# Class products in float32 column groups, a changed order around the first query panel, and the last rows loaded in four pieces

## The chip, the cores and the metric

The kernel runs on the 8 cores of one Trainium2 chip. Each core takes 4 of the 32 images; nothing is exchanged between cores. The metric is the device time in microseconds of the slowest core, and lower is better. A core has five engines with their own instruction streams: TensorE (PE in the profile, its weight loads PEld), VectorE (DVE), ScalarE (ACT), GpSimd (POOL) and SyncE (SP, which here only issues DMAs). They wait for each other on semaphores.

## The reference

A token kernel makes 128 rows of 1024 numbers per image; one class row is put in front; then attention with rotary positions, and a linear layer with binary weights, each behind a layer norm and with a residual:

```
K = sum over n of W'[c, h, n] * exp(dt_Lambda[h, n] * pos)        # h: 128 rows, pos: 1024
h = concat([cls_tok, real(K)], axis=1)                            # 129 tokens
h = h + attention(layernorm(h), wq, wk, wv, wo)                   # 32 heads of 32, 8 key and value heads
h = h + layernorm(h) @ (sum over k of alphas[k] * bases[k]).T
...
q = q * cos + rotate_half(q) * sin                                # the same for k
scores = q @ k.T / sqrt(32), causal
out = softmax(scores) @ v @ wo.T
```

The class token is the same for all images and stands at position 0. The kernel computes its key and value once and works with the differences of the other keys and values from them.

## The kernel before

The program has two parts, which flow into each other on each engine: `prelude` (the token stage) and `transformer`.

The token stage runs 16 steps of 8 rows each (`STEPS`). In a step DVE (L676, L677, L680) and POOL (L416, L417) make products, TensorE multiplies them (L718), ACT evicts the result from PSUM (L493), and SP stores it to `x_tok` in HBM (L336). Between steps TensorE also makes the binary layer's weights (L698). From `x_tok` the rows of all images come back in four quarters of 4 steps, 128 rows each (`load_rows`, L92 to L99). The first two quarters and the class row are normalised within the token stage: tile 0 is the class row, tiles 1 and 2 the quarters 0 and 1. For each, ACT sums and squares (L507 to L518), POOL makes the power -1/2 (L404), ACT applies it (L522, L524), TensorE turns the tile in 8 transposes (L737), ACT rounds the turned tile to the high part (L487, `high_parts`), and DVE subtracts that from the original to get the low part (L663, `low_parts`). When each of these comes is set by `START`, `SQUARE`, `NORM`, `RSTD`, `TURN_AFTER`, `HIGH_AFTER` and `LOW_AFTER` (L110 to L114). Quarters 2 and 3 are loaded into `xn` and normalised by the transformer's steps `ns` (statistics on DVE, power on POOL, L1043) and `n` (L1197); `x` turns them (L1355), with ACT's high part in L1118 and DVE's low part in L1254. In what follows, tile 2 and tile 3 are these two, `x(2)` and `x(3)`, as in the list of steps; the token stage's tile 2, quarter 1, is called its last tile, and tile 1 is quarter 0.

A product of full precision is three matmuls in the type float32r: high by high, high by low, low by high (`three`, L1317 to L1323). So each weight panel of 256 columns also has a high part, made by ACT (L533 for panels 0 and 1, L1114 after that), and a low part (key panel: DVE L682; value panel: POOL L422; later ones: DVE L1240, the last ones POOL L1053). Panel 0 is the value's, 1 the key's, 2 to 5 the query's. Two stage buffers take the panels from HBM in turn; the load of panel n waits until n - 1 low parts are made (L1006).

All engines walk one list of steps written by hand (`schedule`, L758). Its beginning is what the change touches:

```
s = [("ns", 2), ("n", 2), ("ns", 3), ("ck",), ("kp", 0), ("n", 3)] + x(2) + [("kp", 1)] + x(3) + [("split", 2)]
s += [("cv",), ("ckt",), ("cvt",), ("low", 2), ("k", 0), ("split", 3), ("k", 1), ("q", 0), ("low", 3), ("q", 1)]
```

Here `kp` is the part of a key block that needs quarters 0 and 1 only (24 matmuls), `k` the other part of it, `q` a query block (24 matmuls of 512 columns), `split` ACT's high part and `low` the low part of a panel. `ck` and `cv` are the key and the value of the class row: the class column broadcast to 128 columns, times the panel, as three products (24 matmuls, L1362). DVE copies the result to SBUF (L1284) and TensorE turns it back to columns (`ckt`, `cvt`, L1367). Panel n stays in its stage buffer until its low part is made. DVE's order in this stretch: last step (L680), low part of the key panel, `low_parts(1)` for quarter 0, then in `("ns", 2)` the statistics, then `low_parts(2)` for quarter 1. POOL makes the value panel's low part behind the key panel's, then clears the zero columns of the probability buffers `pr` (L1036), and then comes to the powers of the norms.

## Time and profile before

| | |
|---|---|
| median of 3 runs | 313.7 us (313.21 to 314.3) |
| the profiled execution | 312.5 us, its slowest core (3) spans 310.6 us |
| spans of the 8 cores | 305.8 to 310.6 us |
| busy in core 3's span | PE 263.6 us (85%), PEld 238.0 (77%), DVE 206.9 (67%), ACT 163.7 (53%), POOL 151.9 (49%) |
| DMA | 37.66 MB, mean 121 GB/s |

All rows come from the profiled execution. Times within it count from the start of a core's span, and each core has its own. Busy shares are averages over stages of different kinds: a chain and the waits in one stretch tell what a change there is worth. "Idle before" in square brackets behind a row is the time its engine stood still ahead of it, and who ended that.

### The profile page before, as it was taken

The page shows a single profiled execution, that of the slowest core. Times are in us where ns is not written, and L with a number is a line of the kernel's source. Part 1 is how long each engine was busy: PE and PEld are TensorE (multiplying, and loading weights), DVE is VectorE, ACT ScalarE, POOL GpSimd, SP SyncE. Part 2 cuts the span into 40 slices and gives each one's busy share as a digit, 9 for nine tenths or more (in the row PEclk, how much of TensorE's full clock was granted, in tenths as well). Part 3 has the DMA queues.
Part 4 walks back from the last instruction along what each step waited for, and adds up shares of the span by engine and source line. Part 5 has one row for each costly group of instructions (what it writes and reads, how often), then busy time and mean ns, then how long its engine had stood idle before and what let it go on. Part 6 is the DMA issues. An engine that isn't in the chain of part 4 may idle for free.

```text
span 310.6 us, 7669 instructions; the slowest of 8 cores (305.8 to 310.6 us)
## 1 busy us (share of the span) xinstructions
PE 263.6 (85%) x3084; PEld 238.0 (77%) x3084; DVE 206.9 (67%) x373; ACT 163.7 (53%) x446; POOL 151.9 (49%) x127
## 2 busy tenths in 40 slices
PE   0086537877599999999899889999999999999996
PEld 0086437767599988998786577887887899999996
DVE  1999978779964843565949898986897685321111
ACT  2899813487716040036787788877987633300000
POOL 3568999889640375850586449100110178650000
PEclk9998757897989999999999999999999999999999
DMA  7958989746553563401233012300000003411111
GB/s 178 308 159 307 340 280 277 242 162 182 146 188 152 161 247 135 137 0 28 110 135 137 0 22 117 137 2 0 3 3 0 2 16 133 174 39 51 49 38 53
DMA packets 17203, 37.66 MB, mean 121 GB/s; under 512 B 9840, under 2 KB 12432, under 8 KB 13840
## 3 DMA queue, kind: packets, MB, share of 16 engines
q1 hardware_dynamic: 15872, 28.76, 28.7%
q0 software_dynamic: 1152, 8.39, 8.2%
q8 instruction: 25, 0.41, 0.5%
q14 instruction: 10, 0.08, 0.1%
q10 hardware_dynamic: 144, 0.02, 0.1%
HBM read 24.57 MB, written 8.40 MB: 106 GB/s over the span
## 4 chain that ended last, share of the span: by engine, by line
PE 69%; DVE 11%; POOL 8%; issue 6%; ACT 4%; DMA 2%; DVEq 0%; ACTq 0%; POOLq 0%
PE pI L1321 35%; PE pS L1321 17%; PE pT L1426 4%; PE pW L718 3%; PE pS L1415 2%; PE pO L1443 2%; POOL work L416 2%; POOL work L417 2%; ACT pr L1142 2%; DMA logdt<-in_log_dt 2%; PE pW L698 2%; POOL C L385 2%; PE pI L1355 1%; PE pI L1389 1%; DVE work L680 1%
## 5 line engine op out<-in xcount | busy, mean ns | idle before, releaser
L1142 ACT ACTIVATE pr<-pr,top 128x128 f32<-128x128 f32 x128 | 49.5, 393 | 24.4 <-DVE top L1267 24.4
L698 PE MATMUL pW<-pick,base 128*128 128x32 bf16 x768 | 21.0, 180 | 23.1 <-POOL pick L367 16.7
L1321 PE MATMUL pI<-w,th 128*128 128x256 f32 x208 | 39.2, 288 | 1.3 <-DVE x L1306 1.2
L698 PEld LDWEIGHTS pW<-pick,base 128*128 128x128 bf16 x768 | 20.2, 99 | 23.6 <-POOL pick L367 16.8
L718 PE MATMUL pW<-work 128*64 128x64 f32 x512 | 22.9, 258 | 14.3 <-DVE work L680 8.3
L1306 DVE TENSOR_TENSOR x<-pI,x 128x256 f32<-128x256 f32 x37 | 15.4, 419 | 28.7 <-PE pI L1321 28.7
L1321 PEld LDWEIGHTS pI<-w,th 128*128 128x128 f32 x208 | 32.3, 191 | 2.7 <-DVE x L1306 1.6
L718 PEld LDWEIGHTS pW<-work 128*64 128x64 f32 x512 | 21.1, 170 | 15.9 <-issue 12.8
L1094 POOL TENSOR_TENSOR rs<-rs,rope 128x512 f32<-128x512 f32 x9 | 15.5, 1723 | 32.6 <-DVE rs L1208 19.2
L1321 PE MATMUL pI<-w,tl 128*128 128x256 f32 x104 | 29.4, 282 | 0.0
L1321 PE MATMUL pI<-wh,th 128*128 128x256 f32 x96 | 28.3, 295 | 0.0
L1154 ACT ACTIVATE pt<-pT 128x512 f32<-128x512 f32 x32 | 18.9, 590 | 16.1 <-PE pT L1426 12.9
L1321 PE MATMUL pI<-wh,tl 128*128 128x256 f32 x96 | 27.2, 283 | 0.0
L1321 PE MATMUL pI<-wl,th 128*128 128x256 f32 x96 | 27.1, 283 | 0.0
L1142 ACT ACTIVATION_READ_ACCUMULATOR pr<-pr,top 128x1 f32 x128 | 24.6, 192 | 0.0
L1267 DVE TENSOR_REDUCE top<-pr 128x4 f32<-128x516 f32 x32 | 22.1, 691 | 1.1
L1263 DVE TENSOR_TENSOR pr<-pS,mask 128x512 f32<-128x512 f32 x32 | 21.6, 674 | 1.6 <-PE pS L1415 1.5
L1426 PE MATMUL pT<-ident,pr 128*128 128x128 f32 x128 | 19.8, 277 | 3.1 <-ACT pt L1154 3.0
L1083 POOL COPY last_tokens<-rec 128x512 f32<-128x512 f32 x8 | 6.8, 853 | 30.7 <-DVE rec L1275 30.7
L1321 PEld LDWEIGHTS pI<-wh,th 128*128 128x128 f32 x96 | 18.3, 191 | 3.4 <-issue 3.4
L1321 PE MATMUL pI<-th,w 128*128 128x512 f32 x64 | 20.8, 396 | 0.0
L1321 PEld LDWEIGHTS pI<-w,tl 128*128 128x128 f32 x104 | 19.9, 191 | 0.0
(245 smaller groups left out, 770.5 us busy)
## 6 DMA issues: line engine op xcount, KB each, us to landing
stage<-in_panels SPq DMA_DIRECT2D x10, 1024.0 KB, 5.3
base<-in_bases POOLq DMA_DIRECT2D x8, 1024.0 KB, 9.4
wf<-wfs SPq DMA_DIRECT2D x4, 1024.0 KB, 7.1
stage<-wf SPq DMA_DIRECT2D x4, 1024.0 KB, 4.9
x<-x_tok SPq DMA_DIRECT2D x4, 512.0 KB, 8.4
out_tokens<-x SPq DMA_DIRECT2D x16, 128.0 KB, 1.9
x_tok<-xk SPq DMA_DIRECT2D x10, 128.0 KB, 3.6
wfs<-x_tok SPq DMA_DIRECT2D x2, 512.0 KB, 5.0
```

The source lines that it names most:

```text
L385: G_.tensor_tensor(t[:], t[:], mpart("C"), ALU.mult).then_inc(scaled, 1)
L698: last = nc.tensor.matmul(pW[n % 2 if n < LATE else 1][:, i, OB * b:OB * (b + 1)], base[n % NBASE][:, b, P * i:P * (i + 1)], pick[:, NPART ...
L718: last = nc.tensor.matmul(pK[i % 2][64 * r:64 * r + NB * NA, q * NBT:(q + 1) * NBT], G[u][:, h * NB * NA:(h + 1) * NB * NA], b[u][:, h * N ...
L1083: nc.gpsimd.tensor_copy(recb.rearrange("p (m j d) -> p m j d", m=4, j=4), rec[u % 2][:].rearrange("p (j m) -> p m j", m=4).unsqueeze(3) .b ...
L1094: nc.gpsimd.tensor_tensor(both(rs[r % 2][:]), both(rs[r % 2][:]), sin, ALU.mult).then_inc(sin_done, 1)
L1142: last = nc.scalar.activation(v, v, ACT.Exp, scale=-1.0, bias=top[par][:, 4 * j + m:4 * j + m + 1], accum_out=sums[par][:, 4 * j + m:4 * j ...
L1154: nc.scalar.activation(pt[j][:], pT[:], ACT.Copy).then_inc(pt_copied, 1)
L1263: V_.tensor_tensor(v, four(pS[j]), mask[:].unsqueeze(1).broadcast_to([P, 4, T]), ALU.add).then_inc(masked, 1)
L1267: V_.tensor_reduce(tops(top[par], j), with_zero(pr[par], j), AX.X, ALU.min).then_inc(top_ready, 1)
L1306: V_.tensor_tensor(res, bank[:, 0:PW], res, ALU.add).then_inc(item_taken, 1)
L1321: last = nc.tensor.matmul(out, lhs(a, i), rhs(b, i), start=(i == blocks.start and k == 0), stop=(i == blocks.stop - 1 and k == 2))
L1426: last = nc.tensor.transpose(pT[:, m * T:(m + 1) * T], pr[u % 2][:, c:c + T], ident[:])
```

## The change

- `ck` and `cv` are made from the unsplit class column and the unsplit panel in float32. The eight blocks of 128 rows are eight matmuls of 128x32 by 256 columns; the results go to four groups of 32 PSUM partitions, two blocks to each. They stand at the head of the list of steps, and need no high or low part. ACT copies the sums to SBUF.
- `ckt` and `cvt` add the four groups up by products with a column of 1/32 (`share`); for the value one more product of 128x128 by 256 columns spreads the row to all partitions. They come behind `x(3)`, in PSUM banks of their own.
- The class tile's high and low parts in the token stage become one copy of a column of each block (`c32`). `low_parts(0)` goes.
- On DVE `low_parts(1)` comes ahead of the key panel's low part, and `low_parts(2)` ahead of the statistics of tile 2. The value panel's low part goes from POOL to DVE, behind that of panel 2.
- The split of panel 2 on ACT stays behind tile 3. Panels 2 and 3 are loaded into the probability buffers as soon as the token stage's last tile is turned. Panel 4's load waits for the value panel's low part. POOL clears `pr`'s columns behind panel 3's low part.
- ACT applies the norm of the last tile in the token stage after step 14 instead of 13.
- Steps 12 to 14 of the last quarter were loaded together and step 15 alone. Now each is loaded alone; the first of these loads is issued within step 13, and waits for the store of step 12.

```diff
-    SQUARE, NORM, RSTD = 1, 2, 5
+    SQUARE, NORM, RSTD = 1, (2, 2, 3), 5
...
     HIGH_AFTER = (8, 12, STEPS - 1)
-    LOW_AFTER = 11
...
-                    load_rows(sp, mem, io, steps if q == 2 else steps[:-1], mem["xn"][q - 2], mem["rows_loaded"][q - 2])
+                    load_rows(sp, mem, io, steps, mem["xn"][q - 2], mem["rows_loaded"][q - 2])
+
+            def load_last_rows(i):
+                step = STEPS - QUARTER + i
+                load_rows(sp, mem, io, range(step, step + 1), mem["xn"][1], mem["rows_loaded"][1])
...
+                if i == STEPS - QUARTER + 1:
+                    load_last_rows(0)
...
-            load_quarter(3)
+            for i in range(1, QUARTER - 1):
+                load_last_rows(i)
...
+            G_.memset(mem["share"][:], 1.0 / CW).then_inc(mem["share_ready"], 1)
...
-
-            pool.wait_ge(mem["split_high"], 2)
-            pool.wait_ge(key_low, 1)
-            G_.tensor_tensor(mem["w0"][:, 1].rearrange("p i n -> p (i n)"), mem["stage"][0][:],
-                             mem["w0"][:, 0].rearrange("p i n -> p (i n)").bitcast(F32),
-                             ALU.subtract).then_inc(mem["split_low"], 2)
...
+                    if t == 0:
+                        nc.scalar.activation(mem["c32"][:, 4 * half:4 * half + 4],
+                                             pX[half][:, 0:4 * CW].rearrange("p (i c) -> p i c", i=4)[:, :, 0],
+                                             ACT.Copy).then_inc(high_ready, 1)
+                        continue
...
-                for t in after(i, NORM):
+                for t in (t for t, first in enumerate(START) if first + NORM[t] == i):
...
-                if i == LOW_AFTER:
-                    low_parts(0)
...
+            low_parts(1)
             dve.wait_ge(mem["split_high"], 1)
             V.tensor_tensor(mem["w1"][:, 1].rearrange("p i n -> p (i n)"), mem["stage"][1][:],
                             mem["w1"][:, 0].rearrange("p i n -> p (i n)").bitcast(F32),
                             ALU.subtract).then_inc(key_low, 1)
-            low_parts(1)
...
-                        need(pe, low_ready, 2 * (t - 1) + half + 1)
+                        if t == 1:
+                            pe.wait_ge(high_ready, half + 1)
+                        elif t == 2:
+                            pe.wait_ge(low_ready, half + 1)
...
-    s = [("ns", 2), ("n", 2), ("ns", 3), ("ck",), ("kp", 0), ("n", 3)] + x(2) + [("kp", 1)] + x(3) + [("split", 2)]
-    s += [("cv",), ("ckt",), ("cvt",), ("low", 2), ("k", 0), ("split", 3), ("k", 1), ("q", 0), ("low", 3), ("q", 1)]
+    s = [("cv",), ("ck",), ("kp", 0), ("ns", 2), ("n", 2), ("ns", 3), ("n", 3)] + x(2) + [("kp", 1)] + x(3)
+    s += [("cvt",), ("ckt",), ("split", 2), ("low", 2), ("low", 0), ("k", 0), ("split", 3), ("k", 1), ("q", 0), ("low", 3), ("q", 1)]
     s += [("split", 4), ("q", 2), ("low", 4), ("q", 3), ("v", 0), ("v", 1)]
...
+            if step[0] in ("cvt", "ckt"):
+
+                bank[step], before[step] = (6 if step[0] == "cvt" else 7), None
+                continue
...
+        stage_of = lambda n: pr[n - K_PANEL - 1][:, 0:IC * PW] if n in (K_PANEL + 1, K_PANEL + 2) else stage[n % 2][:]
...
-        vrow, krow = mem["last_tokens"][:, 0:KVW], mem["last_tokens"][:, KVW:2 * KVW]
+        vrow, krow = pt[2][:, 0:KVW], pt[2][:, KVW:2 * KVW]
...
-        item_banks = pI + pS
+        item_banks = pI + pS + [pT, pO]
...
-                sp.wait_ge(split_low, n - 1)
+                if n == K_PANEL + 1:
+
+                    sp.wait_ge(mem["rows_turned"], 6)
+                elif n == K_PANEL + 3:
+                    sp.wait_ge(value_low, 1)
+                    sp.wait_ge(class_ready, 1)
+                elif n == K_PANEL + 4:
+                    sp.wait_ge(mem["key_panel_low"], 1)
+                    sp.wait_ge(class_ready, 2)
+                elif n > K_PANEL + 4:
+                    sp.wait_ge(split_low, n - 3)
...
-                sp.dma_start(stage[n % 2][:], src).then_inc(panel_loaded[n % 2], 16)
+                sp.dma_start(stage_of(n), src).then_inc(arrival(n)[0], 16)
...
-            for k in range(XK):
-                pool.wait_ge(mem["tok_stored"][k], 16 * len(range(k, STEPS, XK)))
-            pool.wait_ge(mem["rows_turned"], 6)
-            for t in pr:
-                nc.gpsimd.memset(t[:].rearrange("p (n k) -> p n k", k=TZ)[:, :, T:TZ], 0.0).then_inc(zeros_ready, 1)
...
+                if step == ("low", K_PANEL + 2):
+                    pool.wait_ge(split_low, 2)
+                    for k in range(XK):
+                        pool.wait_ge(mem["tok_stored"][k], 16 * len(range(k, STEPS, XK)))
+                    pool.wait_ge(mem["rows_turned"], 6)
+                    for t in pr:
+                        nc.gpsimd.memset(t[:].rearrange("p (n k) -> p n k", k=TZ)[:, :, T:TZ], 0.0).then_inc(zeros_ready, 1)
...
+                elif kind in ("cv", "ck"):
+                    bank = item_banks[6 if kind == "cv" else 7]
+                    act.wait_ge(class_ready, 1 if kind == "cv" else 2)
+                    nc.scalar.activation((vrow if kind == "cv" else krow)[:], bank[:, 0:KVW], ACT.Copy).then_inc(class_copied, 1)
...
+                    if u == 0:
+                        act.wait_ge(item_taken, ITEM["v", NB - 1] + 1)
...
-                    dve.wait_ge(mem["rows_loaded"][tile - 2], 16 if tile == 2 else 32)
+                    dve.wait_ge(mem["rows_loaded"][tile - 2], 16 if tile == 2 else 16 * QUARTER)
...
-                    statistics(step)
                     if step == ("ns", 2):
                         mem["low_of_last_rows"]()
+                    statistics(step)
...
+                    if panel == V_PANEL:
+
+                        dve.wait_ge(split_high, 2)
+                        V_.tensor_tensor(wl[0].rearrange("p i n -> p (i n)"), stage[0][:],
+                                         wh[0].rearrange("p i n -> p (i n)").bitcast(F32), ALU.subtract).then_inc(value_low, 1)
+                        continue
                     dve.wait_ge(split_high, panel + 1)
-                    if panel == 2:
-                        dve.wait_ge(split_low, 2)
...
-                    if kind in ("cv", "ck"):
-                        dve.wait_ge(mem["tok_stored"][(STEPS - 1) % XK], 16 * len(range((STEPS - 1) % XK, STEPS, XK)))
-                        V_.tensor_copy((vrow if kind == "cv" else krow)[:], bank[:, 0:KVW]).then_inc(item_taken, 1)
-                    elif kind in ("cvt", "ckt"):
-                        src = bank[:, 0:2 * P].rearrange("p (k t) -> p k t", k=2)[:, :, 0]
+                    if kind in ("cvt", "ckt"):
+                        src = bank[:, 0:4].rearrange("p (k t) -> p k t", k=2)[:, :, 0]
                         if kind == "ckt":
                             V_.tensor_scalar(kcls[:], src, ROOT_SCALE, None, ALU.mult).then_inc(item_taken, 1)
                         else:
+                            V_.tensor_copy(vrow[:], bank[:, KVW:2 * KVW])
                             V_.tensor_copy(vcol[:], src).then_inc(item_taken, 1)
...
-                        pe.wait_ge(split_low, panel + 1)
+                        pe.wait_ge(*((value_low, 1) if panel == V_PANEL else (split_low, panel - 1)))
...
-                elif kind in ("cv", "ck"):
-
-                    if kind == "ck":
-                        pe.wait_ge(mem["early_low"], 2)
-                        pe.wait_ge(mem["tokens_evicted"], STEPS)
-                    last = three(bank[:, 0:KVW], lambda k, i: C[k][:, i, 0:1].broadcast_to([P, P]), lambda k, i: W[k][:, i, :])
                 elif kind in ("cvt", "ckt"):
-                    pe.wait_ge(item_taken, ITEM[kind[:2],] + 1)
+                    pe.wait_ge(mem["share_ready"], 1)
+                    pe.wait_ge(class_copied, 1 if kind == "cvt" else 2)
                     row = vrow if kind == "cvt" else krow
                     for kb in range(2):
-                        last = nc.tensor.transpose(bank[:, P * kb:P * (kb + 1)], row[:, P * kb:P * (kb + 1)], ident[:])
+                        last = nc.tensor.matmul(bank[:, 2 * kb:2 * kb + 2], row[:, P * kb:P * (kb + 1)],
+                                                mem["share"][:].broadcast_to([P, 2]), start=True, stop=True)
+                    if kind == "cvt":
+                        last = nc.tensor.matmul(bank[:, KVW:2 * KVW], mem["share"][:].broadcast_to([P, P]), row[:],
+                                                start=True, stop=True)
...
                 elif kind == "k":
+                    pe.wait_ge(item_taken, ITEM["x", 3, 1] + 1)
                     last = key_part(step[1], KEY_PARTS[1])
...
                     pe.wait_ge(mem["key_panel_low"], 1)
-                    pe.wait_ge(mem["early_low"], 6)
+                    pe.wait_ge(mem["early_low"], 4)
+                    pe.wait_ge(mem["tokens_evicted"], STEPS)
                     key_part(step[1], KEY_PARTS[0])
+                elif kind in ("cv", "ck"):
+                    raw = V_PANEL if kind == "cv" else K_PANEL
+                    bank = item_banks[6 + raw]
+                    pe.wait_ge(mem["class_column_ready"], 2)
+                    pe.wait_ge(panel_loaded[raw], 16)
+                    for i in range(IC):
+                        rows = slice(CW * (i % 4), CW * (i % 4) + CW)
+                        last = nc.tensor.matmul(bank[rows, 0:KVW], mem["c32"][:, i:i + 1].broadcast_to([P, CW]),
+                                                stage[raw][:, PW * i:PW * (i + 1)], start=(i < 4), stop=(i >= 4))
+                    last.then_inc(class_ready, 1)
```

Left out are the semaphores' declarations, the renumbered waits on `split_low`, and the places that read a panel through `stage_of`.

## Rows read from the trace of the kernel before

**Rows 1.** Core 3's page, the chain that ended last: shares of the span by engine.

```profile
PE 69%; DVE 11%; POOL 8%; issue 6%; ACT 4%; DMA 2%; DVEq 0%; ACTq 0%; POOLq 0%
```

**Rows 2.** The chain in order of time, core 3: start us, us, what.

```profile
80.45 0.69 DVE work L680
...
84.08 1.92 PE pW L737 x8
86.00 3.52 PE pI L1321 x24
89.52 2.88 PE pS L1321 x24
...
100.86 5.75 PE pS L1321 x48
```

**Rows 3.** Timeline of core 3: start us, us, engine, line, operation, tiles, shapes, count.

```profile
100.61 0.36 PE L1321 MATMUL pS<-th,w 128*128 128x256 f32 x1
```

**Rows 4.** The list of cores: span and granted clock.

```profile
core 3: 310.6 us, clock 0.956
...
core 5: 309.4 us, clock 0.961
```

**Rows 5.** The chain in order of time, core 5.

```profile
80.71 0.69 DVE work L680
...
84.35 1.16 PE pW L737 x8
...
99.56 5.75 PE pS L1321 x48
```

**Rows 6.** Windows, core 3: length, busy of PE, PEld, DVE, ACT, POOL; PEclk; DMA.

```profile
84.00:85.00 1.00, 0.92 (x5) 0.95 (x6) 1.00 (x2) 0.00 (x0) 1.00 (x1) 0.55 0.87 197
...
87.00:88.00 1.00, 1.00 (x9) 1.00 (x8) 0.36 (x1) 0.00 (x0) 1.00 (x2) 0.74 0.45 90
```

**Rows 7.** Timeline of core 3, DVE and ACT, 81 to 85 us.

```profile
81.06 2.28 DVE L682 TENSOR_TENSOR w<-stage,w 128x2048 fp32r<-128x2048 f32 x1
...
81.64 1.24 ACT L524 ACTIVATE wfs<-wfs,p_bias,p_rstd 128x1024 f32<-128x1024 f32 x1
...
83.25 1.28 DVE L663 TENSOR_TENSOR tl<-pW,th 128x512 fp32r<-128x512 f32 x2
```

**Rows 8.** Timelines: tile 3's norm, turns and low parts on core 3, then core 6's statistics.

```profile
90.33 1.29 DVE L1180 BATCH_NORM_STATS2 stats<-xn 128x6 f32<-128x512 f32 x2 [0.81 <-DMA xn<-x_tok]
...
92.71 0.81 DVE L1197 TENSOR_SCALAR xn<-xn,mv,rstd 128x1024 f32<-128x1024 f32 x1 [0.32 <-POOL rstd L1043]
...
95.99 1.03 PE L1355 MATMUL pI<-ident,xn 128*128 128x128 f32 x8
...
97.86 0.68 DVE L1254 TENSOR_TENSOR tl<-pI,th 128x512 fp32r<-128x512 f32 x1
...
92.01 1.29 DVE L1180 BATCH_NORM_STATS2 stats<-xn 128x6 f32<-128x512 f32 x2 [3.15 <-DMA xn<-x_tok]
```

**Rows 9.** The chain, core 3: attention products of a unit, and one class output.

```profile
163.83 1.00 PE pO L1443 x8
...
174.08 0.98 PE pI L1389 x4
```

**Rows 10.** Timeline of core 3: SP's panel load, DVE's first query rotation, fourth panel's low part.

```profile
103.51 0.33 SPq L1009 DMA_DIRECT2D stage<-in_panels  x1
...
112.11 0.69 DVE L1207 TENSOR_TENSOR QT<-pI,rope 128x512 f32<-128x512 f32 x1 [3.44 <-PE pI L1321]
...
124.23 2.27 DVE L1240 TENSOR_TENSOR w<-stage,w 128x2048 fp32r<-128x2048 f32 x1
```

**Rows 11.** Timeline of SP's queue, core 3: loads of the last quarter's rows.

```profile
85.29 0.80 SPq L99 DMA_DIRECT2D xn<-x_tok  x2
```

**Rows 12.** Timelines of POOL: the power in the token stage's last norm, cores 6 and 3.

```profile
80.05 2.41 POOL L404 TENSOR_TENSOR p_rstd<-p_var,minus_half 128x1 f32<-128x1 f32 x1 [0.99 <-ACT p_var L518]
...
80.73 0.55 POOL L404 TENSOR_TENSOR p_rstd<-p_var,minus_half 128x1 f32<-128x1 f32 x1 [0.39 <-ACT p_var L518]
```

36 lines of the change are left out of this document (21 added, 15 removed).

## The prediction

> **What bounds the kernel now.** I read the shares of the chain that ended last first: TensorE holds 69% of it, DVE 11%, POOL 8% [rows 1]. The chain in order of time then says where the others come in. What I need of it lies between 80 and 107 us; five of its rows stand in [rows 2]. DVE finishes the last step of the token stage at 81.14 us (80.45 + 0.69); I call this moment E. Then come, on DVE, the low part of the key panel and that of tile 1, and on TensorE the turns of the last tile of the token stage (1.92), the class key product (3.52), the first key part (2.88), tile 2's turns, the second key part, tile 3's turns, the class value product, as long as a key part, a DVE copy and two pairs of turns, and from there TensorE works nearly without a pause. The first matmul of the remaining key parts starts at 100.61 [rows 3]; I call this T. From T to the end the core needs 310.6 - 100.61 = 210.0 us.
>
> The list of cores [rows 4] gives 310.6 us for core 3, the slowest, and 309.4 for core 5. In the chain of core 5 [rows 5] the last step ends at 81.40 (80.71 + 0.69), T lies 1.30 us ahead of core 3's (99.56 against 100.86 in the chains), and the span is 1.2 shorter. So the stretch after T is a constant, and a core's time is E, plus T - E, plus 210. T - E is 19.5 on core 3 and 17.9 on core 5. Why they differ is in the granted clock: on core 3 it is 0.55 from 84 to 85 us, the lower of its two levels (1.2 GHz) but for the first moments, and 0.74 from 87 to 88, so that it is back at 2.4 GHz near 87.5 [rows 6]. TensorE had been idle, waiting for DVE, ahead of the fall. The last tile's turns take 1.92 us on core 3 and 1.16 on core 5.
>
> **The change, part by part, on core 3's clock.** Every edit that can move the end lies between E and T. I lay the new order out engine by engine.
>
> DVE, from 81.15. The low part of tile 1 now stands ahead of the key panel's: 1.28 us [rows 7], to 82.4; the key panel's 2.28, to 84.7; the low part of the last tile, now ahead of the statistics, 1.28, to 86.05. Then statistics, POOL's power and the norm of tile 2. In the trace that bundle takes from 90.33 to 93.52 for tile 3 (92.71 + 0.81), 3.2 us [rows 8]; tile 2 had waited longer, for POOL, which was busy with the value panel's low part. That wait goes, since the value panel's low part is DVE's now. So tile 2 is normalised at 89.3 and tile 3 at 92.5, if its rows are there.
>
> TensorE. The last tile's turns waited for DVE's low part. They now need only the norm on ACT, which ends at 82.88 (81.64 + 1.24) [rows 7], and so start at 82.95 instead of 84.08. With the clock full, as I take it, they last 1.16, to 84.1. Then the class products: 48 matmuls go, and 16 in float32 come, each 128x32 by 256 columns, four column groups at a time. The trace has two neighbours [rows 9]: the four attention products of a unit, also 128x32 and in four groups, take 1.00 us with 512 columns; the class output's pair, 256 columns in one group, takes 0.98. Four sets of half the columns are 4 x 0.50 = 2.0 us; without any overlap 16 x 0.49 = 7.8 us. I take 2.0, since the form is that of the first row, and keep 7.8 as the other end. They end at 86.1, as does the last low part on DVE (86.05). The first key part runs 86.15 to 89.0; tile 2's turns start at 89.35 (0.3 us of waiting for the norm); the second key part from 90.2 to 93.1; tile 3's turns at 93.1. From the start of those turns to the end of DVE's low parts the trace needs 98.54 - 95.99 = 2.55 us (97.86 + 0.68) [rows 8]. Nothing stands between any more but two small products with the averaging column, so the new T is 93.1 + 2.55 + 0.1 = 95.75. Before, 24 matmuls, a copy and two pairs of turns stood there.
>
> The small products: four of two columns and one of 256. The wide one is half of the pair's 0.98, and I give the four narrow ones as much together; 1.0 us, ending near 95.0, under the 1.7 us in which ACT and DVE split tile 3. Uncovered they would cost that 1.0.
>
> Gain on core 3: 100.61 - 95.75 = 4.85 us. Of it 1.1 is the earlier start of the turns, 0.8 the clock there, 1.5 at the class key product (3.52 to 2.0), less 0.35 of new waiting, and 1.8 behind tile 3.
>
> Things put at nothing, with their cover. (a) DVE gets the value panel's low part, 2.28 us, behind the first query panel's. Ahead of the first query's rotation it was idle 3.44 us [rows 10]. The value split takes 2.28 of them; with the class copies, which now come in the same stretch, I estimate DVE free near T + 9.6 and the first query ready at T + 11.2 to 11.5, so 1.6 us are left. If that cover is gone it costs up to 2.3. (b) Panel 4's load waits for this split, so its issue goes from T + 2.9 (103.51) to T + 5.6; its low part is made only at 124.23, T + 23.6 [rows 10]. At 5 to 6 us for the load and 2 for ACT's split, 10 us are left. x's loads queue behind it in SP, and are used much later. (c) Panels 2 and 3 go into the probability buffers, at once behind the last turns; they were issued when POOL was through, some 3 us later. (d) SP stops in step 13 for the store of step 12, before it sends step 14's. But ACT evicts step 14 earlier, by about the 1.24 us of the norm that stood ahead of it [rows 7], so a hold of under 1.2 us costs nothing, and more delays the last rows by the excess. (e) Two ACT copies of the class rows wait for the products with nothing due behind them until tile 2's turns. (f) A memset of one column goes ahead of POOL's first loads, and the chain begins elsewhere. (g) The low part of the class column leaves DVE in a stretch where the chain runs over POOL.
>
> The last rows: the statistics of tile 3 waited 0.81 us for them on core 3 (90.33), 3.15 us on core 6 (92.01) [rows 8]. The two loads were issued from 85.29 on, when the last store had landed [rows 11]. Now only 128 KB follow the last store. I take them there by 89.3; at the old 90.33 it would be 93.5 instead of 93.1 for the turns, 0.4 us more.
>
> On core 6 another wait stands ahead: POOL's power took 2.41 us beside DVE's key split, against 0.55 on core 3 [rows 12]. With the shorter low parts first, one operand of which is in PSUM, it should be 0.55 and core 6 gains as core 3 does. The Trainium skill (GPSIMD Engine Reference, section Specifications) says that POOL's path to SBUF is shared with DVE, with contention when DVE has two SBUF inputs; the trace agrees with 2.41 against 0.55, and by that rule the value panel's split, now on DVE, would hold POOL's work if there were any; POOL has none until the first key is rotated.
>
> Sum. Core 5 has the latest E: 81.40 + 14.6 = 96.0, + 210 = 306.0; core 3 gives 305.75. The span of the slowest goes from 310.6 to 306.0, and the profiled execution from 312.5 to 307.9. The median of the runs shown is 313.7, 1.2 above the profiled one, so 313.7 - 4.6 = 309.1 us.
>
> **Rivals.** First, the clock. If it falls on the slowest core as it did on core 3, the turns take 1.92 and the products run at half speed until some 87.6: 2.7 us there do the work of 1.35, the products end at 88.25, and T is 97.6. The gain is 3.0, the time 310.7. For it: the fall on core 3 [rows 6]. Against: TensorE had stood idle up to 84.08, and the turns now fill the last 1.1 us of that.
>
> Second, the four transfers do not bring the rows earlier, and two panel loads of 1 MB, 5 us each, directly behind them hold them up by 1.5 to 3 us. Tile 3's turns then start at 95.0 to 96.5, and the time is 310.7 to 312.2, centre 311.5. For it: core 6's wait of 3.15. Against: on core 3 the loads had little beside them and were still 5.0 us under way (85.29 to 90.33), so most of it is not bandwidth.
>
> Third, DVE has no room behind T: its low part delays the first query, 309.1 + 2.3 = 311.4. Against: 3.44 us idle in [rows 10].
>
> Fourth, on the other side: the column groups do not overlap. The products last 7.8 us, end at 91.95, and T comes at 101.25 on core 3 and 101.5 on core 5: a span of 311.5, time 314.6, and 316.3 if the clock is at half for the first of them. It turns slower than before once the sixteen take over 7 us. Against it is the 1.00 us of four such products with twice the columns [rows 9], four times the rate of a pair in one group.
>
> Fifth, they overlap only in part, say as three of four groups: 2.6 us instead of 2.0, time 309.7. The Trainium skill (TensorE: Matmul & The Clock Gate, section Measured speedup vs the span model) has 2.38 for three column groups and 3.07 for four row groups; 7.8 / 3.07 gives an estimate of 2.55 us. The row speaks against that rule: one after the other these four would need 8 x 0.49 = 3.9 us, and they take 1.00.
>
> **How the numbers follow.** Forecast 309.1: 0.60, own range 308.3 to 310.0. Clock 310.7: 0.15. Rows 311.5: 0.08. DVE 311.4: 0.05. No overlap 314.6 and more: 0.05. Partial overlap 309.7: 0.05. The 0.02 left is something outside this stretch. The range from 308.0 to 311.6 leaves out the fourth rival, half of the second, and a little below. 0.3% of 313.7, 0.9 us, is about what a measurement can tell from no change: the cases below 312.8 hold 0.93, and I take 0.04 off for two of them at once (a low clock and late rows): faster 0.89, within 0.05, slower 0.06.
>
> **What the changed profile would show.** Turns of the last tile 1.8 us after DVE's last step; the sixteen products in 2.0 us; no wait on POOL's power of more than 0.6; tile 3's statistics not waiting for rows; T at E + 14.6; 210.0 us from T to the end; DVE idle ahead of the first query's rotation. I am wrong if the clock is at half between E + 2 and E + 6 on the slowest core, if T is later, or if the 210 grows.

## The result, and the profile after

| | before | changed |
|---|---|---|
| median, lowest to highest | 313.51 us (311.9 to 314.83, 6 runs) | 309.53 us (308.81 to 311.48, 6 runs) |
| profiled execution | 312.5 us | 311.48 us |
| spans of the 8 cores in it, their mean | 305.8 to 310.6, 308.6 us | 301.7 to 309.6, 304.6 us |

The ratio is 0.9883, 95% interval 0.9859 to 0.9906: faster by 4.0 us, where 309.1 us and a gain of 4.6 were forecast. Two later comparisons gave less, 0.9927 and 0.9930 (below), with medians of 312.14 and 312.18: outside the range of the forecast (308.0 to 311.6). So the first six runs were on the good side, and it was luck that their median came within 0.4 us of the forecast. Each run lists the span of every core. Over the three sets of the changed kernel (26 runs) and the later ones of before (69) the mean core went from 309.85 to 306.04 us, by 3.8; the slowest of eight, which is what counts, went on average from 312.2 to 309.5, by 2.7 (standard error 0.3). Executions in a second, slower state (one die over 1% longer at a lower clock, or the time over 1.5% above the fastest of the same kernel) are left out of these means, 4 of 30 and 4 of 73; with all of them below 330 us the slowest falls by 2.6. One core varies by 1.8 us around the mean before (standard deviation) and by 2.4 after. That difference is the main thing to learn here, and the cores' own traces show it.

The page of the slowest core, 7: the span, busy time of the engines, and the chain's shares.

```profile
span 309.6 us, 7655 instructions; the slowest of 8 cores (301.7 to 309.6 us)
PE 261.6 (84%) x3074; PEld 234.5 (76%) x3074; DVE 208.5 (67%) x371; ACT 164.3 (53%) x448; POOL 147.4 (48%) x127
...
PE 65%; DVE 10%; DMA 8%; POOL 7%; ACT 5%; issue 4%; SPq 0%; DVEq 0%; ACTq 0%; POOLq 0%
```

The profiled execution itself, with 309.6 us on its slowest core and 311.48 us in all, is far from the 306.0 and 307.9 that the prediction had for it. Against [rows 1] DMA has come into the chain, from 2% to 8%, and TensorE's share is 65% instead of 69%. So core 7 is no example of what was forecast. Core 4 is. Its timeline of DVE has E = 78.45 + 0.69 = 79.14, and then its chain in order of time (start us, us, what):

```profile
78.45 0.69 DVE L683 TENSOR_TENSOR work<-pG,work 128x512 f32<-128x512 f32 x1
79.06 1.28 DVE L668 TENSOR_TENSOR tl<-pW,th 128x512 fp32r<-128x512 f32 x2
80.26 2.28 DVE L686 TENSOR_TENSOR w<-stage,w 128x2048 fp32r<-128x2048 f32 x1
82.46 1.28 DVE L668 TENSOR_TENSOR tl<-pW,th 128x512 fp32r<-128x512 f32 x2
```

```profile
80.73 1.09 PE pW L743 x8
81.82 1.00 PE pT L1452 x16
82.82 0.86 PE pO L1452 x16
...
83.84 3.11 PE pS L1361 x24
...
90.92 0.47 PE pS L1395 x4
...
93.47 5.98 PE pS L1361 x48
```

These answer to [rows 2, 5]. The turns start at E + 1.6, the class products take 1.86 us (two rows of L1452), the first key part starts at E + 4.7 and T is E + 14.33 (93.47). From T to the end of its span of 303.5 it is 210.0. All the steps of the sum are there, and the sum (14.6) was 0.3 too high.

Core 7, in the same execution, has E = 79.50 and T = 97.93, 18.43 later. Its chain:

```profile
80.85 4.58 DMA x_tok<-xk
...
85.93 5.13 DMA xn<-x_tok
91.08 1.30 DVE stats L1218 x2
...
93.46 0.82 DVE xn L1235
...
94.33 0.66 PE pS L1395 x4
```

```profile
82.14 0.36 SPq L338 DMA_DIRECT2D x_tok<-last_tokens  x1
```

```profile
94.33 0.66 PE L1395 MATMUL pS<-ident,xn 128*128 128x128 f32 x4 [2.60 <-DVE xn L1235]
```

The store in the chain is step 14's and takes 4.58 us. The last step's store (the second fence, SP's timeline) is sent at 82.14 and lands at 85.88, and its load follows at 85.93 and takes 5.13. Tile 3's statistics start at 91.08 after a wait of 3.37, where [rows 8] had 0.81 and, on core 6, 3.15. TensorE then stands still (the third fence, its timeline). The windows of core 7 show the price (columns as in [rows 6]):

```profile
92.00:93.00 1.00, 0.00 (x0) 0.00 (x0) 0.73 (x3) 0.00 (x0) 0.12 (x1) 1.00 1.14 287
...
95.00:96.00 1.00, 1.00 (x7) 1.00 (x6) 0.82 (x2) 0.84 (x2) 0.00 (x0) 0.50 1.03 434
...
100.00:101.00 1.00, 1.00 (x6) 1.00 (x6) 1.00 (x2) 0.00 (x0) 0.00 (x0) 0.50 0.00 0
101.00:102.00 1.00, 1.00 (x8) 1.00 (x6) 1.00 (x1) 0.00 (x0) 0.00 (x0) 0.59 0.00 0
```

After the idle time the granted clock is 0.50, the lower level, through the class sums and on into the key parts, and the stretch from T to the end, 210.0 on core 4, is 211.7 here. TensorE idles 2.60 us ahead of tile 3's turns (94.33); the clock costs 2.7 more: from those turns to T 3.60 instead of core 4's 2.55, and 1.7 behind T.

The eight cores of before, of this execution and of the two repeats, by the same reading (E, T and the powers of the token stage in each core's timeline):

| | turns - E | T - E, mean | lowest | highest | cores at 15.0 or less |
|---|---|---|---|---|---|
| before | 3.28 | 19.08 | 17.92 | 20.80 | 0 of 8 |
| changed, profiled | 1.99 | 15.22 | 14.31 | 18.43 | 5 of 8 |
| changed, first repeat | 2.30 | 15.64 | 14.45 | 17.35 | 2 of 8 |
| changed, second repeat | 3.08 | 16.85 | 14.31 | 20.43 | 2 of 8 |

E did not move (mean 79.4 us before, 79.6 over the 24 cores after), nor did the stretch from T to the end (210.1 and 210.2), so the gain lies between E and T. I call a core clean when POOL's power took 0.55 us on it, its clock did not fall ahead of T, and it hardly waited for rows: T - E is then 17.92 before and 14.31 after.

### The profile page after: what moved, and what is told of

Same layout as the page of the kernel before. It is cut to its first block, busy times and chain, and to the rows that moved or that the text cites. A ratio compares the mean times of both kernels' runs of the same rounds, so it can differ in the third digit from the quotient of the medians.

```text
span 309.6 us, 7655 instructions; the slowest of 8 cores (301.7 to 309.6 us)
## 1 busy us (share of the span) xinstructions
PE 261.6 (84%) x3074; PEld 234.5 (76%) x3074; DVE 208.5 (67%) x371; ACT 164.3 (53%) x448; POOL 147.4 (48%) x127
## 4 chain that ended last, share of the span: by engine, by line
PE 65%; DVE 10%; DMA 8%; POOL 7%; ACT 5%; issue 4%; SPq 0%; DVEq 0%; ACTq 0%; POOLq 0%
PE pI L1361 34%; PE pS L1361 15%; PE pT L1477 4%; DMA x_tok<-xk 3%; PE pS L1466 2%; PE pO L1494 2%; PE pW L721 2%; ACT pr L1178 2%; POOL work L422 2%; DMA logdt<-in_log_dt 2%; DMA xn<-x_tok 2%; DMA wfs<-x_tok 2%; POOL C L391 2%; POOL work L423 1%; PE pI L1395 1%
## 5 line engine op out<-in xcount | busy, mean ns | idle before, releaser
L1346 DVE TENSOR_TENSOR x<-pI,x 128x256 f32<-128x256 f32 x37 | 15.4, 419 | 28.7 <-PE pI L1361 28.7
L721 PE MATMUL pW<-work 128*64 128x64 f32 x512 | 21.8, 249 | 14.9 <-DVE work L683 7.9
L721 PEld LDWEIGHTS pW<-work 128*64 128x64 f32 x512 | 19.9, 162 | 16.5 <-issue 13.4
L1126 POOL TENSOR_TENSOR rs<-rs,rope 128x512 f32<-128x512 f32 x9 | 15.5, 1724 | 30.8 <-DVE rs L1246 19.1
L1068 POOL TENSOR_TENSOR rstd<-mv,minus_half 128x1 f32<-128x1 f32 (+1 forms) x7 | 3.8, 548 | 37.3 <-DVE mv L1223 37.3
L1361 PE MATMUL pI<-th,w 128*128 128x512 f32 x64 | 20.8, 396 | 0.0
```

What stands on the lines that cost most here:

```text
L721: last = nc.tensor.matmul(pK[i % 2][64 * r:64 * r + NB * NA, q * NBT:(q + 1) * NBT], G[u][:, h * NB * NA:(h + 1) * NB * NA], b[u][:, h * N ...
L1126: nc.gpsimd.tensor_tensor(both(rs[r % 2][:]), both(rs[r % 2][:]), sin, ALU.mult).then_inc(sin_done, 1)
L1346: V_.tensor_tensor(res, bank[:, 0:PW], res, ALU.add).then_inc(item_taken, 1)
L1361: last = nc.tensor.matmul(out, lhs(a, i), rhs(b, i), start=(i == blocks.start and k == 0), stop=(i == blocks.stop - 1 and k == 2))
```

## The experiments

T - E below is the mean of the eight cores of a profiled execution. Where the timed runs of a kernel give more, I take from them the mean core and the mean of the slowest core. The mean of the slowest of eight moved by 2.3 us between the three sets of the changed kernel (307.9, 309.7, 310.1) and by 0.5 between three of before, so a ratio alone tells little here.

**The changed kernel again**, for its spread.

> The changed kernel once more, as the base for the runs beside it. Seven of eight cores had T at E + 14.3 to 15.5, one at E + 18.4 behind rows that came 3.4 us late. If late rows strike one or another core in each run, the time stays 0.988 of before, about 309.5 us, and the profile again has at least one core whose tile 3 statistics wait over 1.5 us. If that core was a single event, it comes to 0.985, the forecast.

312.14 us (12 runs) against 313.89; ratio 0.9927 (0.9896 to 0.9957). Mean core 306.3, slowest 309.7. T - E 15.64, the highest 17.35 on core 5, which waited 2.40 us for tile 3's rows. All eight cores waited for them, by 0.4 to 2.4, four of them by over 1.5. The time is above both that were expected.

**One group instead of four** for the class products (share 1/128).

```diff
-    last = nc.tensor.matmul(bank[rows, 0:KVW], mem["c32"][:, i:i + 1].broadcast_to([P, CW]), ..., start=(i < 4), stop=(i >= 4))
+    last = nc.tensor.matmul(bank[:, 0:KVW], mem["c32"][:, i:i + 1].broadcast_to([P, P]), ..., start=(i == 0), stop=(i == IC - 1))
```

> The class products in float32 without column groups: eight matmuls of 128x128 by 256 columns each, all into the same 128 rows, and the averaging column at 1/128. By the class output's row (0.49 us for one such product of 32 columns) both take 16 x 0.49 = 7.8 us instead of 1.86, the first key part starts at E + 10.7, T comes at E + 20, and the time is 5 to 6 us above the changed kernel, slower than before. Rival: such matmuls cost less than that row says (0.25 each), 2 us more only, as fast as before.

Ratio 0.9975 (0.9943 to 1.0006), mean core 309.5: the whole gain is gone. T - E is 20.21. The chain of core 5:

```profile
82.69 3.46 PE pT L1451 x16
86.14 3.45 PE pO L1451 x16
89.60 2.87 PE pS L1361 x24
```

6.91 us against 1.86 for the same eight blocks twice, 5.05 us more in the products, and more where the clock is low: 4.92 + 3.45 on core 7. At T less of it arrives: T - E is 18.54 on core 5, against 14.31 on a clean core of the changed kernel, so the groups are worth 4.2 us there. The fourth rival had the size of this mechanism nearly right (7.8 us against the 6.91) and its condition wrong. In one group float32 is also slower than the three products of before, whose 24 matmuls at the full clock took, in the chain of core 5 of before,

```profile
85.51 2.73 PE pI L1321 x24
```

so float32 by itself saves no time on TensorE here. What it spares is the high and low parts, without which the products could not stand at the head of the list. Groups on the float32r products were not tried.

**The key panel's low part first on DVE**, as before, with the rest of the change.

```diff
-            low_parts(1)
             dve.wait_ge(mem["split_high"], 1)
             V.tensor_tensor(mem["w1"][:, 1]..., mem["stage"][1][:], ...).then_inc(key_low, 1)
+            low_parts(1)
```

> The changed kernel with DVE's key panel split ahead of the low part of tile 1, as before the change. By my steps the turns come at E + 2.95 or later instead of 1.4 to 2.8, the first key part at E + 6.0 instead of 4.7 to 5.3, and T at E + 15.3 to 15.8: 1.0 us more, and up to 2.5 on cores where POOL's power meets the split again. Rival: rows of tile 3 set T anyway on the slowest core; then under 0.4 us.

Ratio 0.9911 (0.9882 to 0.9940). On five cores T - E is exactly 15.3, with the turns at E + 2.94; in the chain of core 1:

```profile
79.90 2.20 DVE w L685
82.10 0.61 DVE tl L668
...
82.84 1.16 PE pW L743 x8
84.01 1.00 PE pT L1452 x16
```

So the order is worth 1.0 us on an undisturbed core (15.32 to 14.31). On the other three POOL's power took 2.38 to 2.61, and they turn at E + 4.27. With the changed order the turns of 22 cores without a held power start between E + 1.5 and E + 2.8, since now ACT's norm sets them and no longer DVE, and the norm varies. Their mean T - E, 15.5, is no better than the 15.3 here. The mean core of the timed runs is 307.2 against 306.3 of the changed kernel on the same chip. By these profiles what is left of the order's worth on average comes from fewer held powers (T - E 18.0 to 19.2 on the three cores here); that is argued from 8 and 24 cores.

**That order alone, in the kernel before**: `low_parts(1)` ahead of the key panel's, `low_parts(2)` ahead of the statistics.

> The kernel before with one part of the change alone: DVE makes the low part of tile 1 ahead of the key panel's, and that of the last tile ahead of tile 2's statistics. E is the end of DVE's last step, T the first matmul of the remaining key parts. Theory: the last tile's turns start at E + 2.0 as in the changed kernel (in before at E + 2.94, or at E + 4.3 on the two cores whose POOL power was held), but the class key product with its 24 matmuls still needs the key panel's low part, which is there at E + 3.6. So it gains at most 0.5 us on a core with the clock full: first key part at E + 6.5 instead of 7.0, T - E 17.4 instead of 17.9; cores with a held power gain 1.8. The mean T - E falls from 19.1 to about 18.2, the time by about 1 us, ratio 0.997. Rival: the order is worth its full 1.0 us here too (mean T - E 17.4 or less, ratio 0.994), so that the parts simply add. Second rival: with TensorE idle longer ahead of the class product the clock falls on more cores and the gain is lost (mean T - E 19, ratio 1.000).

Ratio 0.9962 (0.9935 to 0.9988), T - E 18.29, as forecast, but not in the way forecast. On six cores it is 18.1, 0.2 later than the 17.92 of before, though the first key part starts 0.2 to 0.4 earlier on five of them. Timelines of POOL and of DVE, core 0 (last brackets: idle before and who ended it):

```profile
82.23 4.61 POOL L422 TENSOR_TENSOR w<-stage,w 128x2048 fp32r<-128x2048 f32 x1 [3.29 <-DVE w L683]
...
86.90 0.54 POOL L1043 TENSOR_TENSOR rstd<-mv,minus_half 128x1 f32<-128x1 f32 x1
```

```profile
87.48 0.81 DVE L1197 TENSOR_SCALAR xn<-xn,mv,rstd 128x1024 f32<-128x1024 f32 x1 [2.59 <-POOL rstd L1043]
```

POOL makes the value panel's low part as soon as the key panel's is there, now 1.2 us later, and the power of tile 2's norm stands behind it. The saving at the turns is lost there. What was gained is in fewer delayed cores: none with a held power where before had two, and one far behind with a low clock (19.5) where before had two (19.5 and 20.0). So here the new order gains nothing on a clean core, and the wait shown points to the value panel's low part on POOL, which the prediction had named as the reason why tile 2 had waited; moving that part to DVE alone was not tried.

**Two loads of the last rows**, as before, instead of four.

```diff
-                if i == STEPS - QUARTER + 1:
-                    load_last_rows(0)
...
-            for i in range(1, QUARTER - 1):
-                load_last_rows(i)
+            load_rows(sp, mem, io, range(STEPS - QUARTER, STEPS - 1), mem["xn"][1], mem["rows_loaded"][1])
```

> The last quarter's rows in two loads as before (steps 12 to 14, then 15), all else as changed. Theory, that the number of bytes behind the last store counts: the statistics of tile 3 wait 0.4 to 1 us longer than with four loads, and the time rises by 0.3 to 1 us. Rival, that most of the 4 to 5 us of such a load is not bandwidth: the same within 0.3 us. Third: the hold in step 13, which is gone here, delayed the last stores, and the time falls.

Ratio 0.9937 (0.9903 to 0.9970), mean core 306.40 against 306.26 for the changed kernel on the same chip. T - E 15.85, with a held power on one core, and waits for rows up to 1.3 us. The four transfers bring nothing that can be seen.

**The rows of all steps of quarters 2 and 3 spread out**, one load in each step.

```diff
-                if i == STEPS - QUARTER + 1:
-                    load_last_rows(0)
+                if i >= STEPS // 2 + 2:
+                    load_step(i - 2)
```

> The changed kernel with the rows of both last quarters loaded step by step, each two steps behind its store, so that no 512 KB load lies beside the last three stores and SP never holds a store for a landing. Theory: the stores and loads at 80 to 85 us fill the DMA engines, and the last store lands late for it; then the last rows come 1 us earlier, no core waits over 1 us for them (now up to 3.4), and the time falls by 0.5 to 1.5 us. Rival: each round trip through HBM takes its 7 us whatever lies beside it: same waits, same time. Slower by up to 1 if tile 2's rows, the last of which now come a step later, are not there at E + 4.6.

Ratio 0.9899 (0.9862 to 0.9936), T - E 15.99, and waits of 1.05 to 2.39 us on all eight cores. So spreading the transfers out does not bring the last rows earlier: the last store takes 3.0 us on average, and its load, sent when it has landed, 4.3.

**Panels 2 and 3 only behind the rows.**

```diff
                     sp.wait_ge(mem["rows_turned"], 6)
+                    sp.wait_ge(mem["rows_loaded"][1], 16 * QUARTER)
```

> The loads of panels 2 and 3 wait for the last rows to land; nothing else differs. Theory: the two panel loads of 1 MB each, issued directly behind the last row load, share the DMA engines with it and hold it up; then the statistics of tile 3 wait under 0.3 us on most cores and the time falls by 0.5 to 1.5 us against the changed kernel. Rival: the rows are late because of the stores and of tile 2's rows ahead of them; then the waits stay (0.3 to 1.6 us, one core more) and the time is the same within 0.5 us. Slower, by up to 1, if panel 2 now comes after E + 14, when its split is due.

Ratio 0.9881 (0.9843 to 0.9919), T - E 15.84. Four cores had no wait for rows, four still waited 1.5 to 2.1, with no panel under way; DVE on core 2:

```profile
91.27 1.29 DVE L1219 BATCH_NORM_STATS2 stats<-xn 128x6 f32<-128x512 f32 x2 [2.08 <-DMA xn<-x_tok]
```

So the panel loads are not needed for the delay. Core 6 was the slowest for another reason, a power of 2.68 us, T - E 19.19.

**Tile 3 from rows that lie in HBM long since**, those of steps 4 to 7, so that a quarter of the tokens is not its own.

```diff
-                load_rows(sp, mem, io, range(step, step + 1), mem["xn"][1], mem["rows_loaded"][1])
+                load_rows(sp, mem, io, range(step - 8, step - 7), mem["xn"][1], mem["rows_loaded"][1])
...
-            load_rows(sp, mem, io, range(STEPS - 1, STEPS), xn[1], mem["rows_loaded"][1])
+            load_rows(sp, mem, io, range(STEPS - 9, STEPS - 8), xn[1], mem["rows_loaded"][1])
```

> Tile 3 is loaded from the rows of steps 4 to 7, which were stored long before, in place of those of steps 12 to 15: the result for a quarter of the tokens is another, the work is the same, and only the wait for the last stores is gone. Theory that late rows alone keep the slowest core from E + 14.6: no core waits at tile 3's statistics, all have T at E + 14.2 to 15, none has the low clock behind it, and the time falls by 0.8 to 2 us against the changed kernel. Rival, that the slowest core is set by E and the clock and not by rows: the same time within 0.4 us.

Ratio 0.9877 (0.9832 to 0.9923), T - E 15.50, waits of at most 0.93. The loads still land only 7.0 to 10.6 us behind E, so the waits are smaller, but not gone, and T - E is not at 14.2 to 15 on all cores, as the expectation had it. Without the round trip of the rows two cores still have 17.4: the first key part started at E + 8.0 there. The chain of core 1:

```profile
72.18 5.20 DMA wfs<-x_tok
...
81.98 1.98 PE pW L721 x32
83.96 1.90 PE pW L743 x8
85.86 1.86 PE pT L1452 x16
87.73 1.04 PE pO L1452 x16
```

The rows of the token stage's last tile (`wfs<-x_tok`) landed at 77.38, 3.3 us before E, where on core 4 above they landed 4.9 before. ACT's sums, evictions and norm come late one after the other, and TensorE idles up to 81.98. The granted clock is 1.00 from 80 to 81 us, 0.57 in the next and 0.50 from there to 87, and the turns and the first class product run at half rate (1.90 and 1.86 us instead of 1.09 and 1.00). It is the prediction's first rival, with its place as stated, and its start is again a load from HBM.

**The key panel's low part in four instructions** of a quarter each.

```diff
-            V.tensor_tensor(mem["w1"][:, 1]..., mem["stage"][1][:], ...).then_inc(key_low, 1)
+            for k in range(4):
+                c = slice(IC * PW // 4 * k, IC * PW // 4 * (k + 1))
+                last = V.tensor_tensor(mem["w1"][:, 1]...[:, c], mem["stage"][1][:, c], ...)
+            last.then_inc(key_low, 1)
```

> The changed kernel with the key panel's low part on DVE in four instructions of 512 columns. Theory: a POOL power that is issued while that one DVE instruction of 2.28 us runs is held to its end (2.68 us against 0.55 on one core of the run in which the panels waited for rows, 2.41 on a core of the kernel before), which puts the last tile's turns at E + 4.3 to 5.5 instead of 1.4 to 2.8; with short instructions it slips in between, no power takes over 1.3 us, no core turns after E + 3.3, and the time falls by 0.3 to 1 us. Rival: DVE holds POOL across instructions; then a core is still seen with over 2 us, and the time is the same.

Ratio 0.9880 (0.9838 to 0.9921). POOL's power is 0.55 on all cores, but I can't call that shown: on none of them was it issued while DVE was in this low part (core 7 came nearest, with the power at 80.77 and the low part at 80.87). T - E is 16.08, with late turns and a low clock on four cores. The four pieces themselves cost DVE 0.2 us (2.48 instead of 2.28).

**Both additions together** (the low part in four instructions, and panels 2 and 3 behind the rows), and on the same chip **the changed kernel a third time**.

> The changed kernel with two additions: the key panel's low part on DVE in four instructions, and panels 2 and 3 issued only when the last quarter's rows have landed. Theory: two of the chance delays that meet one core or another go (POOL's power held for the length of one DVE instruction, and two loads of 1 MB beside the rows); the power is at 0.55 on all cores, no core turns the last tile later than E + 3.3. What is left is the wait for the rows themselves (0 to 2.4 us) and the clock behind it. Mean T - E 15.2 to 15.7, maximum 17, mean span 304.5 to 305.3, ratio 0.985. Rival: the slowest core is set by the rows and the clock alone, and the two additions bring nothing beyond the changed kernel's spread: mean T - E 15.6 to 16, ratio within 0.002 of the changed kernel's on the same chip.

> The changed kernel once more, on the same chip as the three others, for comparison. Theory: mean T - E 15.2 to 15.7, ratio 0.988 to 0.993, with one or two of the eight cores delayed by 2 to 4 us by late rows, a low clock or a held power of POOL, and not the same cores as before. Rival: the same core is delayed each time, at the same place, so that the delay is no chance but belongs to that core.

309.86 us against 312.18, ratios 0.9872 (0.9841 to 0.9903) and 0.9930 (0.9895 to 0.9964). T - E is 14.69 against 16.85, its highest 15.00 against 20.43; mean core 305.7 against 306.5, slowest 308.1 against 310.2. This version has the lowest ratio of all that ran, though its interval overlaps that of several others. In its profile three cores waited for rows, by 0.14, 0.44 and 0.70, though in the kernel with the later panels alone half of them had waited 1.5 and more, so which addition does what stays open, and six runs are few.

The third profile of the changed kernel shows the worst delay. Core 6, POOL, DVE, and then the chain:

```profile
83.33 2.61 POOL L410 TENSOR_TENSOR p_rstd<-p_var,minus_half 128x1 f32<-128x1 f32 x1 [1.99 <-ACT p_var L523]
```

```profile
83.25 2.28 DVE L686 TENSOR_TENSOR w<-stage,w 128x2048 fp32r<-128x2048 f32 x1
```

```profile
73.46 5.60 DMA wfs<-x_tok
...
87.60 1.97 PE pW L743 x8
89.56 1.87 PE pT L1452 x16
91.43 1.71 PE pO L1452 x16
93.13 3.09 PE pS L1361 x24
```

The rows of the last token tile land at 79.06, so POOL's power comes 80 ns after DVE's 2.28 us began. It lasts until 85.94, 0.41 after DVE's end at 85.53. The turns start at E + 5.47, and at half the rate turns and products take 5.5 us instead of 2.95. T - E is 20.39. Core 2 has the same (power 1.91, T - E 20.43), and in the first repeat and the first profile no core has it: the rival of a fixed bad core falls. In the timed runs of before and of the changed kernel each of the eight was the slowest at some time.

**The value panel's low part twice on DVE**, 2.28 us more behind T.

```diff
                         dve.wait_ge(split_high, 2)
+                        link(V_.tensor_tensor(wl[0]..., stage[0][:], wh[0]..., ALU.subtract))
                         V_.tensor_tensor(wl[0]..., stage[0][:], wh[0]..., ALU.subtract).then_inc(value_low, 1)
```

> The changed kernel with the value panel's low part made twice on DVE, one after the other, which puts 2.28 us more of DVE's work behind T. It measures the room that the prediction gave to DVE there. Theory of the prediction, 1.6 us of room ahead of the first query: T - E stays at 15.2 to 15.8, and the stretch from T to the end grows by 0.7 us, from 210.2 to about 210.9. Rival: no room is left, the stretch grows by 2.3 to 212.5 and the time with it. Second rival: the chain after T does not run over DVE at all until later, and nothing grows (under 0.2).

Ratio 0.9932 (0.9906 to 0.9959), not to be told from the changed kernel's 0.9930. T - E is 16.35, above the 15.2 to 15.8 expected, with one held power (20.5). From T to the end five cores take 210.7 to 210.8, two 210.0 and 210.1, and core 7, at a low clock, 212.2. So 2.28 us more cost 0.7 on most cores, which is what the prediction's 1.6 us of room gives. The room is made differently. DVE ahead of the first query's rotation, first on core 4 of the changed kernel, then here on core 2:

```profile
104.96 0.69 DVE L1245 TENSOR_TENSOR QT<-pI,rope 128x512 f32<-128x512 f32 x1 [2.57 <-PE pI L1361]
```

```profile
109.44 0.69 DVE L1245 TENSOR_TENSOR QT<-pI,rope 128x512 f32<-128x512 f32 x1 [1.25 <-POOL KT L1129]
```

DVE itself had 2.57 us free, more than the 1.6. With the extra work it still stands idle, but now it waits for POOL's part of the first key's rotation, which ends at 109.34 (107.86 + 1.48), 12.4 us behind T; on core 4 of the changed kernel it ended at 103.54 (102.06 + 1.48), 10.1 behind T. So the delay goes through the keys' rotation.

## Why the prediction was right, and where not

The sum, step by step, against core 4:

| step | forecast | measured |
|---|---|---|
| turns of the last tile | E + 1.8 | E + 1.6 |
| both class products | 2.0 us | 1.86 |
| first key part | E + 5.0 | E + 4.7 |
| tile 3's turns | E + 12 | E + 11.8 |
| T | E + 14.6 | E + 14.3 |
| T to the end | 210.0 | 210.0 |

**Right.** The class products overlap as in [rows 9]: 1.00 and 0.86 us. With one group they take 6.91, and the time is that of before. The partial overlap (the fifth rival) and none (the fourth) are out. By the Trainium skill (TensorE: Matmul & The Clock Gate, section Measured speedup vs the span model), with its 3.07 for four row groups, the estimate had been 2.55 us; the measurement decides against it, with 1.86, 3.7 times as fast as one group's 6.91. DVE's room behind T held, as x7 measures, and the third rival is out. The two small products with the averaging column hid under the split of tile 3 on a clean core.

**Missed: the slowest core.** The prediction took the core with the latest E (81.40) and added a clean T - E. That is a core of the best kind. Only 9 of 24 have T - E of 15.0 or less, and the time is the latest of eight, each with a chance of being delayed. The result was then set against core 3 of before, which had such a delay itself: of the 4.6 us forecast, 3.4 are the shorter path of core 5 (309.4 to 306.0), and 1.2 a delay that was taken to vanish. It did not. Before the change, delays stood on cores 0, 3, 6 and 7 (19.5 to 20.8 against 17.92); the change shortens the clean path by 3.6 us and the mean core by 3.8 (T - E in the profiles by 3.2), and the slowest by only 2.7 over all runs. What stood hidden under DVE's 2.9 us (a late norm, late rows) is bare now that the path is short: with the old order in the changed kernel five cores had the same 15.32, and with the new one the cores lie anywhere from 14.31 up. The growth of a core's spread from 1.8 to 2.4 us fits this.

**Missed: the rows.** "tile 3's statistics not waiting for rows" was wrong on 18 of the 24 cores; the waits were 0.3 to 3.4 us. The term was "Now only 128 KB follow the last store. I take them there by 89.3", which is E + 8.2. In the profiles the last rows land at E + 9.3 on average, from 7.4 to 11.6 on the 24 cores, and before at E + 9.3 too, from 8.3 to 12.1; with two loads it is 9.4. The last step's store takes 2.6 us on average with four loads (2.2 before, 2.0 with two), and the load behind it 3.9 (4.1 and 4.2), so what the load gains the store loses. Since the statistics of tile 3 are due earlier against E than before, the same landing now makes them wait. [rows 8] had shown the same wait, and [rows 11] that the load followed the store. I had read the 5.0 us of that load rightly as not bandwidth and then still given the smaller transfer a shorter one. On core 7 the second rival's result came (turns at E + 14.8, where it had E + 13.9 to 15.4), but its cause is not needed: with the panels behind the rows four cores wait all the same.

**Missed: core 6's power.** It "should be 0.55" with the shorter low parts first. But the order only moves the 2.28 us in which DVE has both inputs in SBUF from E to E + 1.1. A power that comes later still meets it: on 2 of the 24 cores, against 2 of 8 before, and 3 of 8 with the old order in the changed kernel. Over all profiles with this low part in one instruction it is 6 of 80 cores with the new order and 5 of 16 with the old. In these 11 cases the power ended 0.41 us after DVE's instruction. The Trainium skill (SBUF — State Buffer, section SBUF: two separate sides) has the pair of ports that DVE and GpSimd share as an exclusive lock, kept for the whole instruction; all eleven agree, with their ends 0.4 us behind DVE's. The condition to look at was when the last token tile's rows land. With the new order the six held cores had them 1.7 to 3.2 us before E, and every other core earlier; with the old order the five held cores had them 4.0 to 4.4 us before E, and every other core earlier. The order moves how late they may come; it does not remove the case.

**Missed: the two at once.** A low clock (0.15) and late rows (0.08) stood as single rivals, and only 0.04 was given to both together. On core 7 one caused the other: the wait for rows left TensorE idle, and the clock fell behind it. The stall cost its own length (2.60 us) and then as much again at the lower level (2.7). Here the two were one rival.

**What stays open.** Whether shorter instructions on DVE free POOL was not tried, since no power met them. Which of the two additions carries the better version is not settled, and why `wfs<-x_tok` lands 1.6 to 3.2 us later against E on some cores than on core 4 wasn't followed further.

## What to carry to other kernels

A product with one useful column need not fill all 128 output columns: in float32, four groups of 32 output columns side by side did eight blocks in 1 us, where one group of 128 took 3.5, more than the three products in float32r that it replaced (2.7). Where the time is that of the slowest of eight cores, a path must be priced from all eight traces, with the delays that they show, and the gain of a shortening is smaller on the slowest core than on a clean one, since what had been hidden comes out. A hand-over through HBM is a store and then a load, here 2.6 and 3.9 us on average and up to 3.8 and 5.4; neither smaller nor spread out pieces shortened it.

## What was not expected of the hardware

- POOL's operation on 128x1 elements, 0.55 us alone, lasted until 0.41 us behind the end of DVE's instruction with two inputs in SBUF, whenever it started within it: 1.91 to 2.68 us. Behind DVE's low parts of a tile, one input of which is in PSUM (L668), it stayed at 0.55 (core 5 of the first repeat: power from 80.06 to 80.61, within the 1.28 us of L668). POOL's larger work is held as well: its first product for the first query (L1126, 128x512), 1.30 us for the keys, took 3.24 from 106.41 on core 4 of the changed kernel, beside DVE's low part of a query panel (106.23 to 108.50).
- Behind an idle stretch of 2.6 us on TensorE the granted clock was 0.50 from 95 to 101 us, 0.59 in the next microsecond and 1.00 from 102 (core 7), though TensorE was busy in every window from 95 on.
- Eight float32 products of 128x32 by 256 columns in four groups took 1.00 and 0.86 us, against 3.46 and 3.45 for the same blocks over 128 output columns: 3.5 and 4.0 times as fast.
